# Flamingo block: the causal mask moved from a VectorE addition into the score matmuls' accumulation

**Trace summary.** One profiled execution on the slowest core, in us unless ns is written; L12 is line 12 of the kernel. 1 busy time (PEld: TensorE's weight loads), 2 busy tenths in 40 slices (PEclk: granted clock), 3 DMA queues, 4 the chain that ended last, 5 costly groups with the idle time before them and its releaser, 6 DMA issues.

```text
span 1734.5 us, 30311 instructions
## 1 busy us (share of the span) xinstructions
PE 1588.0 (92%) x10932; PEld 1263.5 (73%) x10932; DVE 1106.2 (64%) x2114; ACT 1017.1 (59%) x2050; POOL 611.0 (35%) x495
## 2 busy tenths in 40 slices
PE   4579999699999999999994984899999999999898
PEld 2146665388888888888882542788888888888687
DVE  6668887478645455444446566877777777776554
ACT  4368888545433335333334663877887887776543
POOL 5333333133435433343330002454464454443000
PEclk9589999899999999999996896999999999999899
DMA  5746565254444333333410003345334334332210
GB/s 159 197 142 202 191 214 164 95 137 110 110 112 112 107 106 107 107 107 107 115 36 7 7 3 106 104 143 181 120 128 141 122 117 151 122 117 68 74 50 25
DMA packets 111028, 196.15 MB, mean 113 GB/s; under 512 B 16712, under 2 KB 59532, under 8 KB 108064
## 3 DMA queue, kind: packets, MB, share of 16 engines
q1 hardware_dynamic: 110880, 194.21, 36.9%
HBM read 167.64 MB, written 25.73 MB: 111 GB/s over the span
## 4 chain that ended last, share of the span: by engine, by line
PE 76%; DVE 8%; ACT 5%; issue 4%; DMA 3%; POOL 2%; SPq 2%; POOLq 0%; DVEq 0%; ACTq 0%
PE bank L67 17%; PE bank L69 17%; PE bank L68 17%; PE bank L262 4%; PE bank L304 4%; PE bank L290 3%; PE bank L1786 3%; PE bank L1754 3%; POOL e_hidden L1008 1%; PE bank L1776 1%; DMA a_qs<-a_mparts 1%; ACT b_turned L1863 1%; PE bank L1290 1%; PE bank L1289 1%; PE bank L1309 1%
## 5 line engine op out<-in xcount | busy, mean ns | idle before, releaser
L1008 POOL TENSOR_TENSOR e_hidden<-e_gated,e_comb_wide 128x512 f32<-128x512 f32 x132 | 211.3, 1601 | 346.8 <-DVE e_gated L973 331.1
L848 ACT CAST e_hidden_hi<-e_hidden 128x512 fp32r<-128x512 f32 x132 | 82.0, 621 | 320.9 <-POOL e_hidden L1008 320.9
L966 DVE TENSOR_TENSOR e_hidden_lo<-e_hidden,e_hidden_hi 128x512 fp32r<-128x512 f32 x132 | 98.1, 743 | 209.8 <-ACT e_hidden_hi L848 209.8
L69 PE MATMUL bank<-e_x_hi,e_weights_lo 128*128 128x512 f32 (+1 forms) x528 | 209.8, 397 | 0.0
L67 PE MATMUL bank<-e_x_hi,e_weights_hi 128*128 128x512 f32 (+1 forms) x528 | 208.8, 395 | 0.7 <-ACT e_comb_rows L808 0.7
L68 PE MATMUL bank<-e_x_lo,e_weights_hi 128*128 128x512 f32 (+1 forms) x528 | 208.6, 395 | 0.0
L1863 ACT ACTIVATE b_turned<-bank,b_swap_bias 64x512 f32<-64x512 f32 x256 | 174.9, 683 | 32.7 <-PE bank L69 28.3
L481 DVE TENSOR_REDUCE a_negmax<-bank 128x2 f32<-128x512 f32 x256 | 164.5, 683 | 42.3 <-PE bank L262 41.1
L2015 POOL TENSOR_TENSOR b_turned<-b_turned,b_rope_q 128x512 f32<-128x512 f32 x64 | 83.4, 1303 | 238.7 <-ACT b_turned L1863 238.7
L398 ACT ACTIVATE a_exp<-bank 128x512 f32<-128x512 f32 x256 | 143.6, 596 | 30.6 <-PE bank L290 22.1
L69 PE MATMUL bank<-e_weights_hi,e_hidden_lo 128*128 128x256 f32 (+1 forms) x528 | 148.9, 282 | 0.0
(11 more groups left out here) (324 smaller groups left out, 4138.2 us busy)
## 6 DMA issues: line engine op xcount, KB each, us to landing
e_comb_wide<-e_combT SPq DMA_DIRECT2D x130, 256.0 KB, 4.0
e_raw<-in_e_weights SPq DMA_DIRECT2D x64, 384.0 KB, 4.6
b_qk_hi<-b_qk_parts SPq DMA_DIRECT2D x64, 256.0 KB, 2.7
b_qk_lo<-b_qk_parts SPq DMA_DIRECT2D x64, 256.0 KB, 3.0
a_qs<-a_q_parts SPq DMA_DIRECT2D x48, 192.0 KB
a_ks<-a_k_parts SPq DMA_DIRECT2D x48, 192.0 KB
b_qk_parts<-columns SPq DMA_DIRECT2D x32, 256.0 KB, 3.1
b_vw_hi<-b_v_parts SPq DMA_DIRECT2D x16, 512.0 KB, 4.1
```

The source lines that it names most:

```text
L69: return pe.matmul(out, w_lo, x_hi, start=False, stop=stop, skip_group_check=True)
L966: dve.tensor_tensor(lo[0:rows, :], m.hidden[at % 2][0:rows, :], hi[0:rows, :].bitcast(F32), ALU.subtract).then_inc(s.hidden_lo)
L1008: pool.tensor_tensor(m.hidden[i][0:rows, :], m.gated[i][0:rows, :], m.comb_wide[u % E_RING][0:rows, chunk * BANK:(chunk + 1) * BANK], ALU. ...
```

**Starting point.**

- time, median of 3: 1735.78 us
- profiled execution: 1735.78 us, span 1734.5 us
- TensorE matmul busy in the span: 1588.0 us (92%)
- VectorE, ScalarE, GpSimd busy: 64%, 59%, 35%
- first and last score matmul: 1083.3 and 1589.8 us
- chain of work that ended last, by engine: PE 76%, DVE 8%, ACT 5%, issue 4%

**Computes.**

```python
def _attention(h, wq, bq, wk, bk, wv, bv, wo, bo):
    b, s, _ = h.shape
    q = (h @ wq + bq).reshape(b, s, H, HD).transpose(0, 2, 1, 3)
    k = (h @ wk + bk).reshape(b, s, H, HD).transpose(0, 2, 1, 3)
    v = (h @ wv + bv).reshape(b, s, H, HD).transpose(0, 2, 1, 3)
...
    q = q * cos + _rotate_half(q) * sin
    k = k * cos + _rotate_half(k) * sin
    scores = jnp.einsum('bhqd,bhkd->bhqk', q, k) / math.sqrt(HD)
    causal = jnp.tril(jnp.ones((s, s), bool))
    scores = jnp.where(causal[None, None], scores, jnp.finfo(jnp.float32).min)
    probs = jax.nn.softmax(scores.astype(jnp.float32), axis=-1).astype(q.dtype)
    out = jnp.einsum('bhqk,bhkd->bhqd', probs, v)
    out = out.transpose(0, 2, 1, 3).reshape(b, s, H * HD)
    return out @ wo + bo
```

**Change tried.** The mask (0 or a large negative number) and the identity are kept in bf16 as well, made once ahead of the loop. Each step's score bank is begun by one matmul of 128x512 in bf16, identity times mask (the mask repeated for the four sequences), and the four score matmuls add to it. VectorE's addition is gone: it takes the maxima straight from the bank, and ScalarE's exponentials read the bank and write the probabilities. The bank is thus held until the exponentials are done, and TensorE waits for those (`exps`) and no longer for the addition (`masked`). The wait for the probabilities' buffer moves from VectorE to ScalarE.

```diff
--- before.py
+++ after.py
@@ -1506,9 +1506,9 @@
 def attention_memory(k, stack):
     sb = tensors(k, stack, "b")
     pair = lambda name, n: [sb(f"{name}_{half}", [P, n], F32R) for half in ("hi", "lo")]
-    m = namedtuple("m", "split_qk split_o split_v rope rope_q mask norm columns v turned straight probs peak total inv probsT outT")
+    m = namedtuple("m", "split_qk split_o split_v rope rope_q mask mask_16 ident_16 norm columns v turned straight probs peak total inv probsT outT")
     return m([pair(f"qk{i}", NQK) for i in range(2)], [pair(f"o{i}", D) for i in range(2)], [pair(f"vw{i}", NV) for i in range(2)],
-             sb("rope", [P, 2, S]), sb("rope_q", [P, 2, S]), sb("mask", [P, S]), norm_memory(sb, "first"), sb("first_columns", [P, DK, BANK]),
+             sb("rope", [P, 2, S]), sb("rope_q", [P, 2, S]), sb("mask", [P, S]), sb("mask_16", [P, S], BF16), sb("ident_16", [P, P], BF16), norm_memory(sb, "first"), sb("first_columns", [P, DK, BANK]),
              [sb(f"v{i}", [P, CHUNK, GROUP * RD]) for i in range(2)], [sb(f"turned{i}", [P, 2, BANK]) for i in range(2)],
              [sb(f"straight{i}", [P, 2, BANK]) for i in range(2)], [sb(f"probs{i}", [P, CHUNK, S]) for i in range(3)],
              *([sb(f"{n}{i}", [P, CHUNK]) for i in range(2)] for n in ("peak", "total", "inv")),
@@ -1517,7 +1517,7 @@
 
 def block_semaphores(k):
     s = k.sems("b", "small_in tables_in gate_in experts_in pad var root normed rows turned columns x_hi x_lo with_bo "
-               "qk_sums qk_turned qk_straight qk_sine rotated score_sums rope_ready masked peaked exps inverted normalised probs_turned probs_by_dve probs_by_act v_sums v_copied weighed "
+               "qk_sums qk_turned qk_straight qk_sine rotated score_sums constants peaked exps inverted normalised probs_turned probs_by_dve probs_by_act v_sums v_copied weighed "
                "out_hi out_lo proj_sums y_added gate_var gate_root gate_rows gate_turned gate_columns gate_sums gate_copied gate_x_hi gate_x_lo gate_peaked "
                "gate_exps gate_left gate_weights comb comb_turned comb_copied "
                "w_hi w_lo up_sums acted weighted hidden_hi hidden_lo down_sums moe_added out_stored")
@@ -1748,11 +1748,15 @@
     def scores(n):
         i = n % 2
         if n:
-            pe.wait_ge(s.masked, n)
+            pe.wait_ge(s.exps, n)
+        else:
+            pe.wait_ge(s.constants, 2)
+        pe.matmul(banks[SC][:, :].rearrange("p (b s) -> p b s", b=CHUNK), w.ident_16[:, :], w.mask_16[:, :].unsqueeze(1).to_broadcast([P, CHUNK, S]),
+                  start=True, stop=False, skip_group_check=True)
         pe.wait_ge(s.rotated, 2 * (n + 1))
         for b in range(CHUNK):
             last = pe.matmul(banks[SC][:, b * S:(b + 1) * S], w.straight[i][:, 0, b * S:(b + 1) * S], w.straight[i][:, 1, b * S:(b + 1) * S],
-                             start=True, stop=True)
+                             start=False, stop=True, skip_group_check=True)
         last.then_inc(s.score_sums)
 
     def values(n, free):
@@ -1848,8 +1852,10 @@
         act.wait_ge(s.peaked, n + 1)
         if n >= 2:
             act.wait_ge(s.inverted, n - 1)
+        if n >= 3:
+            act.wait_ge(s.probs_turned, n - 2)
         for b in range(CHUNK):
-            last = act.activation(w.probs[n % 3][:, b, :], w.probs[n % 3][:, b, :], ACT.Exp, bias=w.peak[i][:, b:b + 1],
+            last = act.activation(w.probs[n % 3][:, b, :], banks[SC][:, b * S:(b + 1) * S], ACT.Exp, bias=w.peak[i][:, b:b + 1],
                                   accum_out=w.total[i][:, b:b + 1])
         last.then_inc(s.exps)
 
@@ -1938,18 +1944,15 @@
 
     def peaks(n):
         dve.wait_ge(s.score_sums, n + 1)
-        if n >= 3:
-            dve.wait_ge(s.probs_turned, n - 2)
-        dve.tensor_tensor(w.probs[n % 3][:, :, :], by_batch(banks[SC][:, :]), w.mask[:, :].unsqueeze(1).to_broadcast([P, CHUNK, S]), ALU.add).then_inc(s.masked)
-        dve.wait_ge(s.masked, n + 1)
-        dve.tensor_reduce(w.peak[n % 2][:, :], w.probs[n % 3][:, :, :], AX.X, ALU.max, negate=True).then_inc(s.peaked)
+        dve.tensor_reduce(w.peak[n % 2][:, :], by_batch(banks[SC][:, :]), AX.X, ALU.max, negate=True).then_inc(s.peaked)
 
     dve.wait_ge(before.done, NCHUNK)
     for piece in range(INPUT_PIECES):
         input_chunk(0, piece)
     dve.wait_ge(s.tables_in, 2 * DMA)
-    dve.tensor_scalar(w.rope_q[:, :, :], w.rope[:, :, :], SCALE, None, ALU.mult).then_inc(s.rope_ready)
-    dve.wait_ge(s.rope_ready, 1)
+    dve.tensor_scalar(w.rope_q[:, :, :], w.rope[:, :, :], SCALE, None, ALU.mult).then_inc(own.tick())
+    dve.tensor_copy(w.mask_16[:, :], w.mask[:, :]).then_inc(s.constants)
+    dve.tensor_copy(w.ident_16[:, :], k.ident[:, :]).then_inc(s.constants)
     dve.wait_ge(own.sem, own.n)
     for n in range(B_STEPS + 5):
         if n < B_STEPS:
@@ -2006,7 +2009,7 @@
     pool.wait_ge(s.small_in, 4 * DMA)
     for piece in range(6, INPUT_PIECES):
         input_chunk(0, piece)
-    pool.wait_ge(s.rope_ready, 1)
+    pool.wait_ge(s.constants, 2)
     for n in range(B_STEPS + 5):
         if n < B_STEPS:
             for which in range(2):
```

**After the run.** Change in run time: +1.3%.

The changed kernel takes 1759.7 us (median of 4 executions, 1750.6 to 1762.7) against 1737.4 us beside it (4 executions): a ratio of 1.0129, 95% interval 1.0096 to 1.0162. It is slower by 1.3%, and its time lies above the predicted range. The profiled execution took 1760.46 us, with a span of 1759.2 us.

A forecast was written before the change was run, and what follows sets the result against it. The prediction took TensorE, busy throughout the attention, as the bound: 1735.8 us + 14.7 for the mask matmuls - 2.5 for VectorE's dropped addition + 0.5 for waits on the exponentials = 1748.5 us, range 1743.5 to 1754 us.

The forecast's parts named there:

- VectorE's relief: Attention: dropping VectorE's 0.66 us addition per step, 42 us in all, only shortens few TensorE waits and the drain; 2.5 us back.
- the last term: Attention: TensorE's new wait, scores after exponentials, binds only in steps with a table load or norm; 0.5 us added.
- the other two: Attention: the added mask matmul, 14.7 us over 64 steps, and 2.5 us back from VectorE's dropped addition.
- the starting figure: Whole kernel before the change: 1735.8 us, to which the forecast's terms were added.
- TensorE sets the pace, and the added matmul is the main cost: Attention: TensorE is busy all of 100 us, so each of 64 steps pays 0.23 us for the matmul, 14.7 us.
- The wait for the exponentials seldom binds and costs 0.5 us: Attention: in a plain step the exponentials precede TensorE's next scores by 1.7 us; table-load or norm steps may wait, 0.5 us.

**Why the prediction was wrong.**

The measured outcome: the changed kernel is 22 us slower by the medians beside each other, 1759.7 against 1737.4 us, and the prediction was 1748.5 us. Its direction and its main cause were right. The attention became 17.0 us longer, from 506.6 to 523.6 us between its first and last score matmul, for two reasons. The main one is that TensorE, which had no room, got a matmul more in each of 64 steps (11.8 to 14.3 us of the 17.0). The other is that the score bank is now held until the exponentials are done, which TensorE waits for (6.0 us, of which VectorE's relief gives 3.3 back).

The prediction's terms come to 14.7 - 2.5 + 0.5 = 12.7 us; the attention's 17.0 us are 14.3 - 3.3 + 6.0, so the last term is 5.5 us above its forecast and the other two together are 1.2 us below. This miss of 4.3 us alone would not have taken the time out of the range of 1743.5 to 1754 us: 1735.8 + 17.0 = 1752.8 us. What did so is the starting figure, which lies low among the times of the kernel before: their average of 1742.5 us and the 17.0 us make 1759.5 us (last part of this section).

**TensorE sets the pace, and the added matmul is the main cost: right.** With the mask matmul alone put into the kernel before, its attention took 11.8 us more. A plain step went from 7.82 to 8.09 us, at full granted clock in both. The prediction priced the matmul at 0.23 us by the distance of its neighbours, and its scores did start 0.23 us after it; the step grew by 0.27 us. That term was 14.7 us. Between the first and the last score 63 x 0.27 us make 17.0 us, but a part fell into gaps that TensorE had anyway: put into a kernel whose bank was already held until the exponentials, the matmul cost 14.3 us (509.3 to 523.6 us). The 509.3 us are 510.9 measured less 1.6 us that a stretch at 1.2 GHz cost. That 14.7 came out near 14.3 is in part luck, as too low a price met gaps that the prediction didn't count. The Trainium skill ("TensorE: Matmul & The Clock Gate", "Wait — 56ns, not 53.3ns?") states 215.7 ns from start to start for a warm matmul of 512 columns; here the distance is 230 ns, and the measurement decides.

**VectorE's relief gives little back: right in kind.** The prediction gave it 2.5 us. Taking the addition away from a kernel whose bank is released late turned 512.6 us into 509.3 us (again less the clock's 1.6 us), so it is worth 3.3 us, although the addition was 42 us of VectorE's time. Nearly all of it was off the path.

**The wait for the exponentials seldom binds and costs 0.5 us: wrong.** This is the step of the mechanism that failed. The prediction took a plain step, saw the exponentials end 1.7 us before TensorE came to the next scores, and allowed some tenths in the steps where ScalarE loads a table. TensorE waited 11.1 us for them in 11 places, and holding the bank that long cost 6.0 us when nothing else was changed (some waits for VectorE fall away in exchange). The timeline of the kernel after shows one of the waits, on ScalarE and then TensorE:

```profile
1220.65 0.69 ACT L1898 ACTIVATE b_outT_hi<-bank,b_head_bias 128x512 fp32r<-128x512 f32 x1 [0.74 <-PE bank L1790]
1221.36 1.28 ACT L1836 ACT_TABLE_LOAD   x1
1222.65 0.20 ACT L1836 ACTIVATE b_first_rstd<-b_first_rstd 128x4 f32<-128x4 f32 x1
1222.88 1.28 ACT L1858 ACT_TABLE_LOAD   x1
1224.17 0.37 ACT L1858 ACTIVATE b_probs<-bank,b_peak 128x128 f32<-128x128 f32 x1
...
1225.22 0.37 ACT L1858 ACTIVATE b_probs<-bank,b_peak 128x128 f32<-128x128 f32 x1
1225.47 0.21 ACT L1858 ACTIVATION_READ_ACCUMULATOR b_probs<-bank,b_peak 128x1 f32 x1
...
1225.73 0.39 PE L1754 MATMUL bank<-b_mask,b_ident 128*128 128x512 bf16 x1 [0.89 <-ACT b_probs L1858]
```

A norm's square root stands between a step's work and the exponentials of the next. It brings one table load for itself and one back for the exponential: 1.28 + 0.20 + 1.28 us, 2.8 us with the gaps, more than the 1.7 us of slack. The step took 9.13 us in place of 8.09. The kernel before has the same table loads in the same places; there the step at 1214 us ran on at once, because the addition released the bank before them:

```profile
1209.89 0.66 DVE L1943 TENSOR_TENSOR b_probs<-bank,b_mask 128x512 f32<-128x512 f32 x1
...
1212.04 1.28 ACT L1832 ACT_TABLE_LOAD   x1
1213.33 0.20 ACT L1832 ACTIVATE b_first_rstd<-b_first_rstd 128x4 f32<-128x4 f32 x1
1213.55 1.28 ACT L1852 ACT_TABLE_LOAD   x1
...
1215.33 0.94 PE L1754 MATMUL bank<-b_straight 128*128 128x128 f32 x7
...
1216.31 0.18 ACT L1852 ACTIVATION_READ_ACCUMULATOR b_probs<-b_probs,b_peak 128x1 f32 x1
```

The next scores start at 1215.33 us, and the exponentials of the step before end only at 1216.49: the slack that the change needed was already negative there, by 1.2 us, in rows that could be read before. Such a pair of loads comes in eight steps of the attention, as ScalarE's groups in the kernel after show for the square roots of the first norm and of the gate's norm (count, us busy, mean ns of one, idle before):

```profile
L1836 ACT ACT_TABLE_LOAD x5 | 6.4, 1283 | 0.1
...
L1611 ACT ACT_TABLE_LOAD x3 | 3.8, 1283 | 0.1
```

Each of the eight is followed by a wait of the mask matmul, of 0.88 to 2.32 us, together 9.1 of the 11.1 us; the other three waits lie at the start of the attention and in its last step.

The Trainium skill ("ScalarE: Activation LUTs", "What ACT_TABLE_LOAD costs") states about 1283 ns for a table load and a drain of about 1380 ns with every switch. The trace agrees on the load; of a drain it shows nothing, as the exponential starts 0.01 us after its load has ended and each load starts within 0.03 us of the end of the instruction ahead of it.

With the scores issued behind the six matmuls of the values, which gives the exponentials 1.4 us more, the wait fell from 11.1 to 1.7 us and the attention of the changed kernel from 523.6 to 514.0 us (8.2 us of this like for like, as the other 1.4 us come from where the stretch then begins and ends). So the wait is on the path. That the table loads make it is read from the traces, where all eight pairs are followed by a wait and 2.8 us less 1.7 us of slack comes near the 1.04 us by which such a step is longer (9.13 against 8.09); no run took the loads away.

**The parts don't simply add.** Matmul alone +11.8 us, release with relief +2.7 us, both together +17.0 us: 2.5 us more than the sum. Alone, the matmul slips into gaps ahead of the scores. In the changed kernel it stands behind the wait for the bank itself, and cannot fill it; there it costs 14.3 of its 17.0 us. That this order is the reason is an argument from the order of the instructions; no run put the matmul elsewhere.

**The starting figure and the rest of the 22 us.** The prediction started from 1735.8 us and gave the clock of the other stages no term. This figure and the 1737.4 us beside the changed kernel lie at the low end of what the kernel before takes: 44 further executions average 1742.5 us, 1735.5 to 1755.1. What varies is the clock that TensorE is granted in stages that the change doesn't touch: the changed kernel, run twice, began its scores at 1090.9 us after 164 us at 1.2 GHz and at 1084.8 us after 150 us. Averaged over 14 and 44 executions the kernels are 17.5 us apart, close to the attention's 17.0 us. The other 5 us of the first comparison are most likely this chance; the kernel before with nothing but the two constants added had a median 5 us above its neighbour as well, with an unchanged attention.

**What to carry to other kernels.**

When a change moves the release of a buffer behind another engine's work, its price is not read from a plain step but from the worst ones: go through the trace for the steps in which that engine does something rare (here two table loads, 2.8 us) and compare the end of the new releaser with the start of the waiting instruction there. Work taken from an engine with slack is worth what it takes off the waits of the full engine, here 3.3 us for 42 us of additions, and work given to the full engine costs most of its time, here 11.8 to 14.3 of 17.0 us. Where the gap between two kernels is of the size of the variation from one execution to the next, compare the length of the changed stage in the traces before the times.

**What the runs showed of the hardware that was not expected.**

- One wait of TensorE of 2.3 us in a step of the changed kernel was followed in one of its two profiles by 3.4 us at 1.2 GHz, which made that step 9.68 us long in place of 8.08; the other profile stayed at full clock after the same wait, and so did that of the kernel with only the later release after one of 2.5 us.
- The time at 1.2 GHz differs between executions of one program: for the changed kernel it came to between 171 and 201 us, with times of 1750.6 and 1766.2 us at these two ends (from span and mean granted clock).
- ScalarE's exponential of 128x128 took 0.37 us when it read PSUM against 0.39 us from SBUF, while reading its accumulator took 0.21 us against 0.19. VectorE's maximum took 0.66 us from PSUM against 0.69 us from SBUF.
